# First attention, the pieces of preparation dealt anew over the twelve slots of a batch

**Profile.** One profiled execution on the slowest core, in us unless ns is written; L12 is line 12 of the kernel. 1 busy time (PEld: TensorE's weight loads), 2 busy tenths in 40 slices (PEclk: granted clock), 3 DMA queues, 4 the chain that ended last, 5 costly groups with the idle time before them and its releaser, 6 DMA issues. The chain is left out here.

```text
span 3364.7 us, 87950 instructions
## 1 busy us (share of the span) xinstructions
PE 2898.0 (86%) x34420; PEld 2092.7 (62%) x34420; DVE 2329.5 (69%) x3345; ACT 2071.5 (62%) x2759; POOL 1296.3 (39%) x723
## 2 busy tenths in 40 slices
PE   3599999999999999963458999999999999999566
PEld 1266666666666666642334677777777777777565
DVE  6466666666666666658875788888878888887401
ACT  1377777777777777732334666666667766666211
POOL 6122222222222222223420555555555555555211
PEclk9699999999999999985769999999999999999688
DMA  1333333333333333330014111111111111110234
GB/s 38 80 76 77 77 77 79 79 79 76 78 79 79 80 80 79 72 104 0 0 31 194 60 49 49 49 49 49 56 42 57 56 51 55 51 49 16 78 121 132
DMA packets 138185, 225.69 MB, mean 67 GB/s; under 512 B 22391, under 2 KB 98968, under 8 KB 136505
## 3 DMA queue, kind: packets, MB, share of 16 engines
q1 hardware_dynamic: 135257, 215.00, 22.4%
q0 software_dynamic: 2528, 5.12, 0.5%
HBM read 119.59 MB, written 22.21 MB: 42 GB/s over the span
## 5 line engine op out<-in xcount | busy, mean ns | idle before, releaser
L2276 POOL TENSOR_TENSOR probs_lo<-probs,probs_hi 125x896 f16<-125x896 f32 x384 | 735.7, 1916 | 658.7 <-ACT probs_hi L2095 658.7
L2089 ACT ACTIVATE probs<-shifted,mask_bias 125x896 f32<-125x896 f32 x384 | 400.2, 1042 | 404.3 <-DVE shifted L2136 380.0
L1043 DVE TENSOR_REDUCE maxima<-psum 112x1 f32<-112x496 f32 (+1 forms) x1024 | 510.1, 544 | 169.8 <-PE psum L822 166.2
L1147 POOL TENSOR_TENSOR kc<-kc,krs 128x1536 f32<-128x1536 f32 x64 | 220.4, 3444 | 745.8 <-ACT krs L980 745.8
L2200 DVE CUSTOM_DVE_ANT_0 masked<-psum,bias_row 128x1500 bf16<-128x1500 f32 x224 | 385.4, 1720 | 168.9 <-PE psum L1944 160.5
L1991 PE MATMUL psum<-rows_hi,probs_hi 125*128 125x129 f16 x2688 | 478.3, 221 | 19.3 <-DVE resid L2144 8.4
L1995 PE MATMUL psum<-rows_hi,probs_lo 125*128 125x129 f16 x2688 | 477.1, 221 | 0.0
L1993 PE MATMUL psum<-rows_lo,probs_hi 125*128 125x128 f16 x2688 | 476.3, 220 | 0.0
L2136 DVE TENSOR_TENSOR shifted<-psum,shift 125x896 f32<-125x896 f32 x384 | 417.5, 1087 | 47.8 <-PE psum L1976 47.0
L996 ACT ACTIVATE probs<-psum 124x896 f32<-124x896 f32 x384 | 355.2, 925 | 134.5 <-PE psum L808 134.5
L2095 ACT ACTIVATE probs_hi<-shifted,mask_bias 125x896 f16<-125x896 f32 x384 | 394.3, 1027 | 0.0
(11 more groups left out here) (377 smaller groups left out, 5539.0 us busy)
## 6 DMA issues: line engine op xcount, KB each, us to landing
key_stack<-key_hi SPq DMA_DIRECT2D x512, 96.0 KB
key_stack<-key_lo SPq DMA_DIRECT2D x256, 96.0 KB
rows<-in_ctx_dram SPq DMA_DIRECT2D x32, 750.0 KB
bias_row<-bias_scratch SPq DMA_DIRECT2D x32, 750.0 KB, 4.1
rows_raw<-in_ctx_dram SPq DMA_DIRECT2D x96, 248.0 KB
w<-in_L_ffn_w_dram SPq DMA_DIRECT2D x16, 1024.0 KB, 7.7
q_hi_scratch<-q_stage_hi SPq DMA_DIRECT2D x4, 1792.0 KB, 5.7
q_lo_scratch<-q_stage_lo SPq DMA_DIRECT2D x4, 1792.0 KB, 10.1
```

Source lines behind the costliest of these rows:

```text
L1043: last = v.tensor_reduce(k.maxima[:, m, c:c + 1], k.bank(maxima_bank(m, b), (0, TT), hi - lo, lo), AX.X, ALU.max)
L2089: a.activation(k.probs[j % 2][0:CH1, :, :].rearrange("p h c -> p (h c)"), src, ACT.Exp, bias=bias, scale=SCALE1 / (UP * UP)).then_inc(p_do ...
L2276: g.tensor_tensor(k.probs_lo[j % 3][:, :], k.probs[j % 2][0:CH1, :, :].rearrange("p h c -> p (h c)"), k.probs_hi[j % 3][:, :], ALU.subtrac ...
```

**Starting point.**

| | before |
|---|---|
| time, median of 3 (us) | 3364.88 (3364.66 to 3365.03) |
| the profiled execution's own time (us) | 3366.79 |
| its span in the profile (us) | 3364.7 |
| PE / PEld busy (us) | 2898.0 / 2092.7 |
| DVE / ACT / POOL busy (us) | 2329.5 / 2071.5 / 1296.3 |
| one odd batch, 623.45 to 663.87 us: PE / ACT / DVE busy of 40.42 us | 39.34 / 31.68 / 28.01 |

**Task.**

```python
def _L0_xattn_ref(x, y, Wq, bq, Wk, bk, Wv, bv, Wkv_dca, ...):   # 16 heads of 16
    y_dca, y_main = y[:, -16:, :], y[:, :-16, :]                 # 16 and 1484 keys
    kv_dca = (y_dca @ Wkv_dca + bkv_dca).reshape(b, 16, 2, H, HD)
    k_dca, v_dca = _ln(kv_dca[:, :, 0], ...), kv_dca[:, :, 1]
    q = _ln((x @ Wq + bq).reshape(b, s1, H, HD), qn_w, qn_b)
    kv = concatenate([y_main @ Wk + bk, y_main @ Wv + bv], -1).reshape(b, s2, H, 2 * HD)
    k, v = _ln(kv[..., :HD], kn_w, kn_b), kv[..., HD:]
    ctx = softmax(q k^T * HD ** -0.5) v                          # per head
    ctx_dca = softmax(q k_dca^T * HD ** -0.5) v_dca
    return (ctx + ctx_dca) @ Wo + bo
```

**Modification.** It edits one table, the order of the pieces in the slots. Nothing is added or removed, and every piece stays in its slot. In slots 0, 5 and 10 one piece goes behind the product with the values, in slot 1 W0.0 does; in slots 3 and 4 an M piece goes ahead; and in most slots with M pieces in the second list, the piece that ScalarE reads is put behind them.

```diff
-SLOTS0 = {0: (["K1.0"], []),
-          1: (["K1.1", "W0.0"], ["OT.0"]),
+SLOTS0 = {0: ([], ["K1.0"]),
+          1: (["K1.1"], ["OT.0", "W0.0"]),
           2: (["K1.2"], ["W0.1"]),
-          3: (["V1.0", "V1.1"], ["M0.0", "V1.2", "M0.1", "M0.2"]),
-          4: (["W0.2", "M1.0", "M1.1"], ["C.0", "M1.2", "M2.0"]),
-          5: (["W1.0", "M2.1", "M2.2"], ["Y.0", "M3.0", "M3.1"]),
-          6: (["M3.2", "W1.1"], ["SD.0", "SD.1"]),
-          7: (["W1.2"], ["WD.0", "M4.0", "M4.1"]),
-          8: (["T.0", "M4.2", "T.1"], ["M5.0", "T.2", "M5.1", "M5.2"]),
-          9: (["K0.0", "M6.0"], ["M6.1", "K0.1", "M6.2"]),
-          10: (["M7.0", "K0.2", "M7.1"], ["M7.2"]),
+          3: (["V1.0", "M0.0", "V1.1"], ["M0.1", "M0.2", "V1.2"]),
+          4: (["M1.0", "W0.2", "M1.1"], ["M1.2", "M2.0", "C.0"]),
+          5: (["M2.1", "M2.2"], ["Y.0", "M3.0", "M3.1", "W1.0"]),
+          6: (["W1.1", "M3.2"], ["SD.0", "SD.1"]),
+          7: (["W1.2"], ["M4.0", "M4.1", "WD.0"]),
+          8: (["T.0", "M4.2", "T.1"], ["M5.0", "M5.1", "M5.2", "T.2"]),
+          9: (["K0.0", "M6.0"], ["M6.1", "M6.2", "K0.1"]),
+          10: (["M7.0", "M7.1"], ["M7.2", "K0.2"]),
           11: (["V0.0", "R.0", "R.1"], ["V0.1", "V0.2"])}
```

**Estimate beforehand.** TensorE was taken to bound the first attention; 1.5 us in every batch, +0.5 in odd and -0.35 in even ones made 3.2 us a pair, 51 us in 16 pairs, shaded to 35: 3400 us, range 3368 to 3422.

**Effect.** The edit cost 2.1% of the run time.

The changed kernel takes 3434.92 us (median of 4, 3434.15 to 3436.67) against 3364.77 us before in the same comparison: a ratio of 1.0212 (95% interval 1.0194 to 1.0229), 70 us slower.

What follows compares the result with a forecast made beforehand.

Steps and rivals of the forecast that it cites:

- K0.2 last, and ScalarE late: Slot 10: ScalarE starts reading K0.2 later, so V0.1 and the next scores slip by 0.8 us.
- The maxima in a row: Slot 8: M5.2 waits for the 0.68 us read of M5.0, which T.2's transposes covered before: 0.6 us.
- +0.5 us in the odd batch and -0.35 in the even one: Slot 3's wait leaves 0.5 us in odd batches; the lost M3.2 wait gives 0.35 us net in even ones.
- 0.65 us for M0.2: Slot 3: M0.2 waits until 639.2 where TensorE would be ready at 638.5, delaying V1.2 and the next scores: 0.65 us.
- the earlier start of the M2 pieces: Even batch: with W1.1, it covers M3.2's 0.87 us wait for the read of M3.0; 0.35 us net for both.
- the swap in slot 6: Even batch: W1.1, with the earlier M2 pieces, covers M3.2's 0.87 us wait for M3.0's read; 0.35 us net for both.
- the strongest argument for a gain: New waits hide in unseen slack; only the even batches' 0.87 us goes: 14 us, 3351 us; faster by over 0.2%: 0.12.
- small waits in slot 9: Slot 9: small new waits add 0.1 us in every batch.
- The shading: Whole sum: 51 us cut to 35, as part of it may overlap other waits.

**Why the kernel became slower, and where the prediction was off.**

**The main cause.** The kernel became 70 us slower because the new order makes TensorE wait, in a stage where TensorE is the limit: it leaves bare the reads of a bank that TensorE's next piece needs, and it makes ScalarE late for a read on which TensorE waits. In one pair of batches TensorE lost 4.22 us: 1.81 in slot 11, 1.46 in slot 8, 0.46 in slots 3 to 7, 0.32 in slot 9 and 0.17 in slot 10. By runs of single rows of the table, slot 10 alone cost 38 us, slot 8 alone 23 and slots 0 to 7 alone 13, which make 74 for the 70 measured. Putting slots 8 and 10 back into the changed kernel removed 48 of the 70 us. Slot 9 cost 10 us where slot 10 was as before (the difference of two runs). Beside the changed slot 10 it costs nothing by the slots' lengths: slot 9 is 0.16 us longer, but slot 10 takes 2.82 us and not 3.11, because a K0 piece now stands between two maxima, and slot 11 is 5.20 us with it or without it. That is an estimate; no run changes slot 9 beside slot 10.

**K0.2 last, and ScalarE late: the largest part.** The prediction said that K0.2 at the end of slot 10 makes ScalarE's chain late (reads of K0.2, exponential of chunk 11, read of V0.0), and that V0.1, which takes V0.0's bank, slips by 0.8 us a batch. This was right in its mechanism and near in size. In the trace after, TensorE waits 0.63 us for that read in every batch and slot 11 takes 5.20 us for 4.30, 0.90 more. With K0.2 alone moved to the end of slot 10 the kernel became 38 us slower; 0.38 of its 1.28 us a batch lies in slot 10, where M7.1 waits for the read of M6.2; of this 0.09 is left in the full change. ScalarE works in the order of its program: the scores of chunk 11 had started at 601.53 us, yet their exponential began at 603.35, right behind the last read of K0.2. By the Trainium skill, page "PSUM — Partial Sum Buffer", section "Engine vs sequencer instructions", the queues of ScalarE and VectorE are strict first in, first out; the trace agrees with its 603.35.

**The maxima in a row: right in kind and near in size.** The prediction had 0.6 us a batch for M5.2, which in slot 8 waits for the read of M5.0 on the same bank once T.2 no longer stands between them. Slot 8 grew by 0.72 us, 0.56 of it the flagged wait, and this row alone cost 23 us. With the order M5.0, M5.1, T.2, M5.2 the kernel took 3364.25 us, no different from before: T.2's transposes only have to stand somewhere between two maxima of one bank. The Trainium skill, page "Perfetto Trace Analysis", section "Matmuls", advises to let independent matmul groups rotate through banks so that the read of one overlaps the next group's matmuls. The runs agree, and show one size that was enough: M5.1 and 0.68 us of transposes (594.41 to 595.09 us in the trace after) against a read of 0.68 us. With M5.1 alone between the two, TensorE waited.

**Slots 3 to 7: two wrong steps in a small net.** The prediction had +0.5 us in the odd batch and -0.35 in the even one; by the start of slot 8 the difference was +0.56 and -0.10 on TensorE. In slots 3 and 5 the mechanism was off.

- In slot 3 it had 0.65 us for M0.2, which waits for the read of M0.0. That wait is about 0.27 us. But M0.0, moved ahead of V1.1, needs the split keys, which are ready only 1.4 us behind the start of the slot (574.3 against 572.9 us in one batch), and TensorE stood 0.3 us before it in every batch; this wait it overlooked. The two together lengthen slot 3 by 0.6 us, so that its figure came near by luck.
- It counted the earlier start of the M2 pieces in slot 5 as a help. With W1.0 moved from ahead of them to the end, they follow at once on M1.2 and M2.0, whose banks they need. M2.2 starts 0.58 us behind M2.1 in the trace after, where two M pieces in a row without a wait are 0.21 us apart, and slot 5 of the even batch takes 4.28 us for 3.77. That takes back most of the 0.87 us that the swap in slot 6 wins.
- The swap itself is good: alone it made the kernel 12 us faster, 3352.59 us. So the strongest argument for a gain had its price right (14 us by the prediction, 12 measured); what failed it is the rest of the table, whose waits did not hide in any slack.

TensorE in the kernel after, M2.1 and M2.2 in slot 5 of an even batch:

```profile
624.47 0.42 PE L822 MATMUL psum<-key_hi,q_block 128*112 128x496 f16 x1
625.05 0.42 PE L822 MATMUL psum<-key_hi,q_block 128*112 128x512 f16 x1 [0.17 <-DVE maxima L1043]
```

**Slot 9: too small, and without its second effect.** The prediction had 0.1 us a batch for small waits in slot 9. The slot grew by 0.16. With slots 8 and 10 put back into the changed kernel, slot 9 cost 0.3 us a batch, as K0.1 read last makes ScalarE 0.2 us late and TensorE waits for it at V0.1. The prediction named this path for K0.2 and not for K0.1.

**The shading: the step that failed.** The terms summed to 51 us (3.2 us a pair, 16 pairs), and the prediction then took 35, "as part of it may overlap other waits", for 3400 us with an upper end of 3422. Measured were 4.22 us a pair and 70 us, 3434.92. The shading had no reading of the trace behind it, and none of the waits that the sum had priced hid in another one: slots 3, 8, 9 and 11 each grew by about the priced wait or by more. It is 16 of the 35 us by which the forecast was too low and the largest single error. The other 19 us are terms that were all somewhat small: a pair lost 1.46 us in slot 8 for 1.2, 1.98 in slots 10 and 11 for 1.6, 0.32 in slot 9 for 0.2 and 0.46 in slots 3 to 7 for 0.15. Against that, 16 pairs were counted where the last one loses next to nothing, and 3.6 us of the measured time lie outside the stage. Unshaded, the sum would have been 3416 us, still 19 us short.

**What to carry to other kernels.**

In an order of work for an engine that is the limit, look for each pair of users of one bank at what lies between them: here it had to cover the read of the first user. T.2 one place later still covered it and cost nothing, two places later it cost 23 us. And look at what the reader of a slot's last piece does next: if the engine at the limit will wait for it, the late read is paid there, one slot on. Where an engine is the limit and has few waits, a sum of new waits is not to be shaded unless a trace or a run shows which two overlap. A table of many moves is best timed row by row: here one of the ten changed rows won 12 us by itself, while the whole table lost 70.

**What the runs showed that I had not expected.**

The same VectorE instructions take very different times in different slots. The split of the keys (L1030, a 1488- and a 16-column instruction) takes 3.75 us behind slot 2, while GpSimd forms the query blocks, and 1.38 us behind slot 6, where GpSimd is idle. And the sum of the two attention parts (L1069), 0.54 us before, takes 1.40 us where the change puts it earlier, into GpSimd's normalisation of the keys. VectorE, kernel after:

```profile
569.21 1.40 DVE L1069 TENSOR_TENSOR att<-parts 112x128 f32<-112x128 f32 x1
570.54 3.75 DVE L1030 TENSOR_SCALAR key_hi<-kc,lnwb 128x1488 f16<-128x1488 f32 x2
...
587.03 1.38 DVE L1030 TENSOR_SCALAR key_hi<-kc,lnwb 128x1488 f16<-128x1488 f32 x2
```

GpSimd, kernel after:

```profile
567.02 3.44 POOL L1147 TENSOR_TENSOR kc<-kc,krs 128x1536 f32<-128x1536 f32 x1 [17.92 <-ACT krs L980]
570.41 1.77 POOL L1138 TENSOR_TENSOR q_block<-q_hi,same_head 128x896 f16<-128x896 f32 x1
572.15 2.11 POOL L1130 TENSOR_TENSOR q_diag<-q_stack,row_parity 96x896 f16<-96x896 f32 x1
```

The ends match. In nearly all batches L1069 ends 0.15 us behind GpSimd's L1147, in the kernel before as in the one after, although it starts at another point of it; and the split behind slot 2 ends 0.03 us behind GpSimd's L1130 in all 31 batches that have it, with 1.13 us for its 16-column instruction, which takes 0.22 us behind slot 6. That GpSimd holds the VectorE instructions back is read from these times; no experiment took its work away. If it is so, GpSimd's work also sets when the split keys are ready, and with them when M0.0 can start.
